# A fused Mamba, attention and expert kernel on one core: dt, B and C from one 40-column product, B repeated by DMA, softplus moved to ScalarE and GpSimd

## The chip, the cores and the metric

The kernel runs on 1 core of a Trainium2 chip, in fp32. The metric is the device time of one execution in microseconds. Before the change it is 15403.98 us, the median of 3 runs.

## What is computed

The input x has 32 samples of 128 channels x 64 sequences x 22 positions. Each sample goes through a Mamba block run forwards and backwards over the 22 positions, a fusing product and a layer norm, then an additive causal attention over the 1408 tokens, then a layer of 8 experts of which 2 are taken. The change is in the Mamba block, once per direction:

```python
xz = x @ in_w.T                                  # xi, z
xc = silu(conv_b + sum(xp[:, k:k+L, :] * conv_w[:, k] for k in range(4)))
dbl = xc @ xproj_w.T                             # 8 + 16 + 16 = 40 columns
dt, Bm, Cm = split(dbl, [8, 24])
dt = softplus(dt @ dt_w.T + dt_b)                # 256 channels
A = -exp(Alog)                                   # 256 x 16
h = exp(dt * A) * h + (dt * u) * B               # per position, state 256 x 16; u = xc
y = sum over the 16 states of h * C
y = (y + xc * D) * silu(z);  out = y @ out_w.T
```

## The kernel before

**Tiles and units.** A sample's 64 sequences are cut into 3 chunks of 22, 21 and 21 sequences (484 or 462 columns, the free dimension). A chunk in one direction is a unit: 6 units per sample (`UNITS`), 192 in all plus one that is computed ahead. The 256 channels x 16 states of a unit are spread over partitions as 16 groups (`NG`) of 16 channels x 8 states (`SS`), and each group has the two halves of the states (`NSH`) side by side. One group is a step K, so a sample has 96 steps.

**A step.** `exp` (ScalarE, L711, two per step) writes exp(dt * A) into PSUM. `dbu` (GpSimd, L671) writes DBU = (dt * u) * B. `scan` (VectorE, L1050, two per step) runs the recurrence over positions into HS. `con` (VectorE, L1061) writes HC = HS * C, where C lies in two PSUM banks repeated over the partitions. `add` (TensorE, L857) sums HC over the states with a selector matrix. `exp` and `dbu` read RR, which holds dt and dt * u of the group's 16 channels, each repeated 8 times over the partitions. DMA fills RR (L640) out of a buffer `hand` in HBM, and SyncE (the queue SP) issues it. RR and DBU have two buffers.

**Preparing a unit.** During the steps of unit u - 1, unit u is prepared: `x1`, `x2`, `x3` give XC (convolution on TensorE L869 to L870, tanh on ScalarE L729, product on VectorE L1082). `dt1` (TensorE, L884) is the product of XC with a matrix w_dt that already contains xproj and dt_w. `dt2` (VectorE) adds the bias (L1107) and writes the value clamped at 80 to SP (L1110). `e` (ScalarE, L735) is exp, `l` is ln(1 + .) (L741, with its own activation table, so one table load ahead of it and one behind it). `sp` (VectorE, L1115) takes the maximum of the two as softplus. `du` (GpSimd, L680) is dt * XC. `store` (L628) sends both to `hand`. `b1` (TensorE, L893) and `b2` (ScalarE, L748) give B repeated over the partitions, by a weight matrix w_bc that repeats each state's column 16 times. `c` (TensorE, L838) does the same for C, at the start of the unit itself, because its two PSUM banks are in use until the last `con` of the unit before.

**The order.** Every engine runs its jobs in a fixed order. `plan` lists all jobs of a loop body with an engine, an assumed duration in us, a due time in steps and the jobs that they follow, and `arrange` simulates them and hands out three shared PSUM banks. The loop body handles the steps of sample n together with the end of the attention and of the experts of sample n - 1 and the attention of sample n. It ends with a barrier of all engines. VectorE further does norms, expert products and copies; ScalarE does the attention's tanh (L760), which is its largest group.

## Time and profile before

| | |
|---|---|
| Time, median of 3 runs | 15403.98 us (15378.24 to 15405.87) |
| Profiled execution, its own time | 15424.69 us |
| Its span | 15423.0 us |
| Mean granted TensorE clock | 0.942 |
| VectorE busy | 13877.8 us, 90% |
| TensorE matmuls busy | 13418.6 us, 87% |
| ScalarE busy | 11227.7 us, 73% |
| GpSimd busy | 7674.7 us, 50% |
| DMA | 1751.31 MB, 114 GB/s |

Busy time counts the instructions of an engine; what is missing to the span is time in which it waited or had nothing to do. TensorE's matmuls are pipelined and their ends are modelled. "Releaser" is the instruction whose end let a waiting one start.

### The profile page before, as it was taken

What the parts mean: (1) busy time and instruction counts of PE and PEld (TensorE: products, weight loads), DVE (VectorE), ACT (ScalarE), POOL (GpSimd) and SP (SyncE); (2) the same over time, 40 slices, a digit from 0 to 9 for tenths busy, and PEclk for the clock granted to TensorE, in tenths of its full rate; (3) what the DMA queues carried; (4) which work ended last, traced back from release to release, by engine and by line L of the source; (5) the groups of instructions that cost most, each with busy time, mean ns of one, the idle gap of its engine ahead of it and who ended that gap; (6) DMA issues with size and microseconds to landing.
All of it is one profiled execution on the core that took longest, in us unless ns stands there. A gap on an engine that the chain in (4) does not pass through costs nothing. (4 is left out here: it accounts for less than half of the span.)

```text
span 15423.0 us, 205065 instructions
## 1 busy us (share of the span) xinstructions
PE 13418.6 (87%) x65468; PEld 5769.8 (37%) x65468; DVE 13877.8 (90%) x19364; ACT 11227.7 (73%) x20814; POOL 7674.7 (50%) x4170
## 2 busy tenths in 40 slices
PE   6888888888888888888888888888888888888888
PEld 2333333333333333333333333333333333333333
DVE  7998999998999999999999989999998999889995
ACT  4777777767777677777777777777777777677776
POOL 4544455444554455555555545555544555445552
PEclk8999999999999999999999999999999999999998
DMA  4433344434343434444443434434433334333441
GB/s 119 120 114 112 114 115 121 113 113 116 112 119 114 113 115 116 115 118 114 114 115 114 120 109 116 116 115 119 116 114 112 113 115 118 112 113 114 114 119 54
DMA packets 989144, 1751.31 MB, mean 114 GB/s; under 512 B 70426, under 2 KB 967107, under 8 KB 987972
## 3 DMA queue, kind: packets, MB, share of 16 engines
q1 hardware_dynamic: 987972, 1736.82, 39.5%
q8 instruction: 596, 9.76, 0.3%
q14 instruction: 576, 4.72, 0.1%
HBM read 1527.98 MB, written 208.61 MB: 113 GB/s over the span
## 5 line engine op out<-in xcount | busy, mean ns | idle before, releaser
L671 POOL TENSOR_TENSOR DBU<-RR,BR 128x924 f32<-128x924 f32 (+1 forms) x3072 | 6712.2, 2186 | 6199.2 <-DVE HS L1050 5866.4
L1050 DVE TENSOR_TENSOR_SCAN HS<-ps,DBU 128x484 f32<-128x484 f32 (+1 forms) x6144 | 6711.1, 1120 | 568.7 <-ACT ps L711 530.2
L760 ACT ACTIVATE THS<-GR,FC 128x384 f32<-128x384 f32 (+11 forms) x10752 | 5760.2, 597 | 314.5 <-PE ps L908 282.2
L711 ACT ACTIVATE ps<-RR,aneg 128x462 f32<-128x462 f32 (+1 forms) x6144 | 3840.9, 631 | 2442.1 <-DVE HS L1050 2031.1
L1061 DVE TENSOR_TENSOR HC<-HS,ps 128x924 f32<-128x924 f32 (+1 forms) x3072 | 3467.3, 1130 | 287.5 <-PE ps L838 126.3
L857 PE MATMUL ps<-HC,sel 128*32 128x484 f32 (+1 forms) x12288 | 2933.3, 599 | 196.8 <-DVE HC L1061 196.3
L908 PE MATMUL ps<-THS,w2b 128*32 128x512 f32 (+8 forms) x21504 | 2652.3, 510 | 326.5 <-ACT THS L760 313.7
L857 PEld LDWEIGHTS ps<-HC,sel 128*32 128x32 f32 x12288 | 713.6, 114 | 1936.6 <-issue 1428.7
L869 PE MATMUL ps<-XP,w_conv 128*128 128x462 f32 (+1 forms) x3088 | 1406.5, 599 | 26.1 <-DVE G L1095 20.4
L908 PEld LDWEIGHTS ps<-THS,w2b 128*32 128x32 f32 x21504 | 548.4, 111 | 1604.8 <-ACT THS L760 869.9
L838 PE MATMUL ps<-XC,w_bc 128*128 128x462 f32 (+1 forms) x1536 | 861.7, 718 | 272.8 <-issue 193.0
L869 PEld LDWEIGHTS ps<-XP,w_conv 128*128 128x128 f32 x3088 | 577.3, 197 | 767.0 <-issue 684.9
L991 PE MATMUL ps<-ew,X3T 128*128 128x512 f32 x1408 | 796.7, 649 | 68.9 <-DVE PR L1238 28.9
L884 PE MATMUL ps<-XC,w_dt 128*128 128x462 f32 (+1 forms) x1544 | 706.2, 580 | 61.1 <-DVE XC L1082 34.0
L729 ACT ACTIVATE TH<-ps 128x462 f32<-128x462 f32 (+1 forms) x772 | 426.1, 552 | 422.9 <-PE ps L870 159.5
L893 PE MATMUL ps<-XC,w_bc 128*128 128x462 f32 (+1 forms) x1544 | 701.5, 581 | 31.5 <-ACT GR L787 25.1
L1004 PE MATMUL ps<-ident,PR 128*128 128x128 f32 x5632 | 703.6, 280 | 0.0
L680 POOL TENSOR_TENSOR SP<-DT,XC 128x462 f32<-128x462 f32 (+1 forms) x386 | 502.9, 1319 | 386.6 <-DVE DT L1115 386.6
L1004 PEld LDWEIGHTS ps<-ident,PR 128*128 128x128 f32 x5632 | 676.6, 197 | 0.0
L929 PEld LDWEIGHTS ps<-XH,ET 128*128 128x128 f32 x4224 | 524.6, 197 | 314.6 <-issue 119.0
L929 PE MATMUL ps<-XH,ET 128*128 128x129 f32 x4224 | 573.9, 287 | 73.3 <-DVE ET L1122 39.2
L838 PEld LDWEIGHTS ps<-XC,w_bc 128*128 128x128 f32 x1536 | 360.6, 247 | 711.0 <-issue 711.0
(138 smaller groups left out, 12551.9 us busy)
## 6 DMA issues: line engine op xcount, KB each, us to landing
RR<-hand SPq DMA_DIRECT2D x4096, 231.0 KB
RR<-hand SPq DMA_DIRECT2D x2056, 242.0 KB
hand<-DT SPq DMA_DIRECT2D x128, 462.0 KB, 6.1
hand<-SP SPq DMA_DIRECT2D x128, 462.0 KB, 6.3
hand<-DT SPq DMA_DIRECT2D x65, 484.0 KB, 2.9
hand<-SP SPq DMA_DIRECT2D x65, 484.0 KB, 2.9
XL<-in_x SPq DMA_DIRECT2D x33, 704.0 KB, 4.7
XB<-in_x SPq DMA_DIRECT2D x64, 256.0 KB, 5.7
```

The source lines that it names most:

```text
L671: pool.tensor_tensor(DBU[:, K % 2, :, 0:w], RR[:, K // 2 % 2, 1, g % 2, 0:w].unsqueeze(1).broadcast_to([P, NSH, w]), BR[:, u % 2, :, 0:w], ...
L711: act.activation(ps[:, DA_BANK + j, 0:w].rearrange("p (s v) -> p s v", v=V)[:, :, 1:V], RR[:, K // 2 % 2, 0, g % 2, 0:w].rearrange("p (s v ...
L760: act.activation(THS[:, t % RING, 0:L], GR[:, a:a + L], ACT.Tanh, bias=FC[:, 16 * it + 4 * q + r:16 * it + 4 * q + r + 1]).then_inc(th_att, 1)
L838: last = pe.matmul(ps[:, C_BANK + j, 0:w], w_bc[:, d, k, NSH + j, :], XC[:, u % 2, k, 0:w], start=(k == 0), stop=(k == H2 - 1))
L857: last = pe.matmul(ps[32 * t:32 * t + 32, Y_BANK, 0:w], sel[:, par, :], HC[:, (2 * b + i) % NHC, j, 0:w], start=False, stop=(2 * r + i) % ...
L869: pe.matmul(o, w_conv[:, d, t, h * P:(h + 1) * P], taken(d, c, t), start=(t == 0), stop=False)
L908: pe.matmul(ps[32 * q:32 * q + 32, S, 0:L], w2b[:, r, :], THS[:, (t + q) % RING, 0:L], start=(r == 0), stop=(r == 3), skip_group_check=Tru ...
L929: last = pe.matmul(ps[:, A, 0:P + 1], ET[:, jt * P:(jt + 1) * P], XH[:, jt, :], start=(jt == 0), stop=(jt == it))
L991: pe.matmul(ps[:, A, 0:4 * P], X3T[:, k * P:(k + 1) * P], ew[:, 4 * e:4 * e + 4, :].rearrange("p e n -> p (e n)"), start=True, stop=True). ...
L1004: pe.matmul(o, PR[:, e, :], ident[:, :], start=False, stop=False)
L1050: dve.tensor_tensor_scan(HS[:, K % 2, j, 0:w], ps[:, DA_BANK + j, 0:w], DBU[:, K % 2, j, 0:w], 0.0, ALU.mult, ALU.add).then_inc(scan_done, 1)
L1061: dve.tensor_tensor(HC[:, K % NHC, :, 0:w], HS[:, K % 2, :, 0:w], ps[:, C_BANK:C_BANK + NSH, 0:w], ALU.mult).then_inc(hc_done, 1)
```

## The change

One product with 40 output columns (`cp1`, weights `w_cp`) gives dt (8 rows), B (16 rows) and C (16 rows) of a unit. ScalarE copies it to an SBUF tile CP (`cp2`), whose 41st row is ones. `dt1` is now a product of CP with an unfused w_dt that has the bias as its last row. B is stored from CP to HBM (`bs`, 16 rows) and read back repeated over the partitions (`bl`, two DMAs). `c` multiplies CP with a 0/1 selector, one matmul per half instead of two. Softplus becomes relu(x) + ln(1 + exp(-|x|)): absolute value and Relu by ScalarE out of PSUM (`dt2`), the sum by GpSimd (`sp`). The clamp goes. The setup gets 16 selects and 3 memsets more on GpSimd and two loads that wait for them. Core of the diff:

```diff
-                        add(("dt1", u, h), "pe", 1.9, at + 6 + h, ("x3", u, 1), old and ("store", u - 1, 1) or None,
-                            h and ("dt1", u, 0) or None, frees=("dt2", u, h))
-                        add(("dt2", u, h), "dve", 0.9, at + 7 + h, ("dt1", u, h))
-                        add(("e", u, h), "act", 0.58, at + 8 + 0.2 * h, ("dt2", u, h), h and ("e", u, 0) or None)
-                        add(("sp", u, h), "dve", 0.57, at + 9 + 0.2 * h, ("l", u))
-                        add(("du", u, h), "pool", 1.2, at + 9.5 + 0.2 * h, ("sp", u, h), h and ("du", u, 0) or None)
-                        add(("b1", u, h), "pe", 1.9, at + 10 + h, ("x3", u, 1), h and ("b1", u, 0) or None,
-                            not first and u >= 2 and ("dbu", NG * (u - 1) - 1) or None, frees=("b2", u, h))
-                        add(("b2", u, h), "act", 0.56, at + 10.5 + h, ("b1", u, h))
+                        add(("dt1", u, h), "pe", 0.95, at + 7.2 + h, ("cp2", u), h and ("dt1", u, 0) or None,
+                            frees=("dt2", u, h))
+                        add(("dt2", u, h), "act", 1.1, at + 7.6 + h, ("dt1", u, h), h and ("dt2", u, 0) or None,
+                            old and ("store", u - 1, 1) or None)
+                        add(("e", u, h), "act", 0.58, at + 8.8 + 0.2 * h, ("dt2", u, h), h and ("e", u, 0) or None)
+                        add(("sp", u, h), "pool", 1.3, at + 9.6 + 0.2 * h, ("l", u), h and ("sp", u, 0) or None)
+                        add(("du", u, h), "pool", 1.3, at + 10 + 0.2 * h, ("sp", u, h), h and ("du", u, 0) or None)
...
-                    add(("l", u), "act", 3.0, at + 8.5, ("e", u, 1))
+                    add(("cp1", u), "pe", 1.9, at + 6, ("x3", u, 1), frees=("cp2", u))
+                    add(("cp2", u), "act", 0.55, at + 6.6, ("cp1", u), not first and ("c", u - 1) or None,
+                        old and ("dt1", u - 1, 1) or None, old and ("bs", u - 1) or None)
+                    add(("bs", u), "sp", 1.0, at + 7.5, ("cp2", u), not first and u >= 2 and ("dbu", NG * (u - 2)) or None)
+                    add(("bl", u), "sp", 3.0, at + 11.5, ("bs", u), not first and u >= 2 and ("dbu", NG * (u - 1) - 1) or None)
+                    add(("l", u), "act", 3.0, at + 9, ("e", u, 1))
...
+                        if what == "bs":
...
+                            sp.wait_ge(cp_ready, u - U0 + 1)
+                            if not first and u >= 2:
+                                sp.wait_ge(dbu_done, NG * (u - 2) + 1)
+                            sp.dma_start(hand_b[u % 2, :, 0:w], CP[RANK:RANK + STATE, 0:w]).then_inc(st_b, 16)
+                        if what == "bl":
...
+                            sp.wait_ge(st_b, 16 * (u - U0 + 1))
+                            if not first and u >= 2:
+                                sp.wait_ge(dbu_done, NG * (u - 1))
+                            for j in range(NSH):
+                                sp.dma_start(BR[:, u % 2, j, 0:w],
+                                             hand_b[u % 2, SS * j:SS * (j + 1), 0:w].unsqueeze(1).broadcast_to([SS, DL, w])
+                                             ).then_inc(ld_b[u % 2], 16)
...
+                        if what == "sp":
...
+                            pool.wait_ge(sp_ready, H2 * (u - U0) + h + 1)
+                            pool.tensor_tensor(DT[:, h, 0:w], DT[:, h, 0:w], SP[:, h, 0:w], ALU.add).then_inc(dt_done, 1)
...
+                            act.activation(CP[0:CPN, 0:w], ps[0:CPN, bank_of[("cp1", u)], 0:w], ACT.Copy).then_inc(cp_ready, 1)
...
+                            act.activation(SP[:, h, 0:w], o, ACT.Abs)
+                            act.activation(DT[:, h, 0:w], o, ACT.Relu).then_inc(dt_in, 1)
...
-                            act.activation(SP[:, h, 0:w], SP[:, h, 0:w], ACT.Exp).then_inc(e_done, 1)
+                            act.activation(SP[:, h, 0:w], SP[:, h, 0:w], ACT.Exp, scale=-1.0).then_inc(e_done, 1)
...
                             for j in range(NSH):
-                                for k in range(H2):
-                                    last = pe.matmul(ps[:, C_BANK + j, 0:w], w_bc[:, d, k, NSH + j, :], XC[:, u % 2, k, 0:w],
-                                                     start=(k == 0), stop=(k == H2 - 1))
-                                last.then_inc(c_ready, 1)
+                                pe.matmul(ps[:, C_BANK + j, 0:w], sel_c[:, j, :, :].rearrange("p s l -> p (s l)"),
+                                          CP[:, 0:w], start=True, stop=True).then_inc(c_ready, 1)
...
-                            dve.tensor_scalar(DT[:, h, 0:w], ps[:, bank_of[("dt1", u, h)], 0:w], dtb[:, d, h:h + 1], None,
-                                              ALU.add).then_inc(dt_in, 1)
-                            dve.wait_ge(dt_in, i + 1)
-                            dve.tensor_scalar(SP[:, h, 0:w], DT[:, h, 0:w], 80.0, None, ALU.min).then_inc(tm_ready, 1)
...
-                            dve.tensor_tensor(DT[:, h, 0:w], DT[:, h, 0:w], SP[:, h, 0:w], ALU.max).then_inc(dt_done, 1)
```

## Rows read from the trace of the kernel before

**Rows 1.** Head of the page: span, busy us and share of each engine.

```profile
span 15423.0 us, 205065 instructions
...
PE 13418.6 (87%) x65468; PEld 5769.8 (37%) x65468; DVE 13877.8 (90%) x19364; ACT 11227.7 (73%) x20814; POOL 7674.7 (50%) x4170
```

**Rows 2.** Groups of VectorE by line: busy us, mean ns | idle before, releasers.

```profile
L1050 DVE TENSOR_TENSOR_SCAN HS<-ps,DBU 128x484 f32<-128x484 f32 (+1 forms) x6144 | 6711.1, 1120 | 568.7 <-ACT ps L711 530.2 <-POOL DBU L671 37.3
L1061 DVE TENSOR_TENSOR HC<-HS,ps 128x924 f32<-128x924 f32 (+1 forms) x3072 | 3467.3, 1130 | 287.5 <-PE ps L838 126.3 <-issue 89.7 <-DVE HS L1050 1.7
...
L1110 DVE TENSOR_SCALAR SP<-DT 128x462 f32<-128x462 f32 (+1 forms) x386 | 357.9, 927 | 13.2
L1107 DVE TENSOR_SCALAR DT<-ps,dtb 128x462 f32<-128x462 f32 (+1 forms) x386 | 266.1, 689 | 2.5 <-PE ps L884 2.5
L1115 DVE TENSOR_TENSOR DT<-DT,SP 128x462 f32<-128x462 f32 (+1 forms) x386 | 254.7, 700 | 3.8 <-ACT SP L741 2.6
...
L1146 DVE SCALAR_TENSOR_TENSOR YN<-OB,rs,lnw 128x128 f32<-128x128 f32 x352 | 223.7, 692 | 1.1 <-POOL rs L692 1.1
```

**Rows 3.** Stretches: length, busy us per engine, granted clock, DMA share, GB/s.

```profile
7240.00:7320.00 80.00, 74.67 (x400) 32.54 (x397) 75.43 (x91) 63.37 (x119) 41.70 (x22) 1.00 0.45 123
7400.00:7480.00 80.00, 64.32 (x315) 27.30 (x307) 73.65 (x113) 51.84 (x106) 42.14 (x25) 0.91 0.38 111
...
7145.00:7618.00 473.00, 413.33 (x2044) 177.45 (x2044) 432.55 (x603) 350.30 (x650) 240.32 (x130) 0.95 0.41 115
```

**Rows 4.** Single lines: duration ns min/median/max, first and last start.

```profile
L838 PE MATMUL ps<-XC,w_bc x1536: 548/569/1177, 93.8 to 15156.9; 128*128 128x462 f32 x128, 128*128 128x484 f32 x64
...
L1110 DVE TENSOR_SCALAR SP<-DT x386: 401/414/2007, 68.3 to 15196.2; 128x462 f32<-128x462 f32 x128, 128x484 f32<-128x484 f32 x65
...
L1146 DVE SCALAR_TENSOR_TENSOR YN<-OB,rs,lnw x352: 327/340/2393, 266.9 to 15238.6; 128x128 f32<-128x128 f32 x176
```

**Rows 5.** Groups of TensorE by line.

```profile
L838 PE MATMUL ps<-XC,w_bc 128*128 128x462 f32 (+1 forms) x1536 | 861.7, 718 | 272.8 <-issue 193.0 <-DVE HC L1061 58.3 <-PEq L1271 21.5
...
L884 PE MATMUL ps<-XC,w_dt 128*128 128x462 f32 (+1 forms) x1544 | 706.2, 580 | 61.1 <-DVE XC L1082 34.0 <-DVE DT L1107 26.5 <-ACT X L811 0.6
...
L893 PE MATMUL ps<-XC,w_bc 128*128 128x462 f32 (+1 forms) x1544 | 701.5, 581 | 31.5 <-ACT GR L787 25.1 <-DVE ET L1122 6.5
```

**Rows 6.** Order of time at a body's start: start us, us, instruction [idle before].

```profile
7149.33 2.22 DVE L1050 TENSOR_TENSOR_SCAN HS<-ps,DBU 128x484 f32<-128x484 f32 x2 [4.60 <-ACT ps L711]
...
7149.94 5.13 PE L838 MATMUL ps<-XC,w_bc 128*128 128x484 f32 x8 [5.99 <-issue]
...
7155.18 1.16 DVE L1061 TENSOR_TENSOR HC<-HS,ps 128x968 f32<-128x968 f32 x1 [3.62 <-PE ps L838]
```

**Rows 7.** Groups of ScalarE by line.

```profile
L741 ACT ACT_TABLE_LOAD x193 | 247.6, 1283 | 3.4
...
L748 ACT ACTIVATE BR<-ps 128x462 f32<-128x462 f32 (+1 forms) x386 | 207.8, 547 | 6.7 <-PE ps L893 5.3
```

**Rows 8.** Groups of GpSimd by line.

```profile
L671 POOL TENSOR_TENSOR DBU<-RR,BR 128x924 f32<-128x924 f32 (+1 forms) x3072 | 6712.2, 2186 | 6199.2 <-DVE HS L1050 5866.4 <-issue 255.4 <-DMA RR<-hand 40.5
L680 POOL TENSOR_TENSOR SP<-DT,XC 128x462 f32<-128x462 f32 (+1 forms) x386 | 502.9, 1319 | 386.6 <-DVE DT L1115 386.6
```

**Rows 9.** Order of time around one du, GpSimd and VectorE.

```profile
7120.64 2.75 POOL L680 TENSOR_TENSOR SP<-DT,XC 128x484 f32<-128x484 f32 x2 [0.60 <-DVE DT L1115]
7126.42 2.17 POOL L671 TENSOR_TENSOR DBU<-RR,BR 128x924 f32<-128x924 f32 x1 [3.04 <-DVE HS L1050]
...
7124.15 2.13 DVE L1050 TENSOR_TENSOR_SCAN HS<-ps,DBU 128x462 f32<-128x462 f32 x2 [1.99 <-ACT ps L711]
```

**Rows 10.** DMA queue of the page: packets, MB, share of 16 engines.

```profile
q1 hardware_dynamic: 987972, 1736.82, 39.5%
```

**Rows 11.** Waits of the queue SP at the stores; their landing.

```profile
SPq L628 <- DVE DT L1115: 627.3, 100, 30.9
...
DMA to landing us min/median/max: 2.7/5.9/8.4
```

More of the change, by code:

```diff
@@ L436, in plan @@
                         add(("dbu", K), "pool", 2.15, K - 0.5, K >= 2 and ("scan", K - 2, 1) or None, K and ("dbu", K - 1) or None,
-                            fresh and ("load", K // 2, 1) or None, *([("b2", u, j) for j in range(NSH)] if u else []))
+                            fresh and ("load", K // 2, 1) or None, u and g == 0 and ("bl", u) or None)
                         for j in range(NSH):
@@ L443, in plan @@
                     for u in range(UNITS):
[L444 removed]
+                        add(("c", u), "pe", 1.9, NG * u - 0.5, u and ("con", NG * u - 1) or None, u and ("cp2", u) or None)
                         for r in range(NG // 2):
@@ L655, in _ @@
                                 sp.wait_ge((ld_dt, ld_du)[k][j], 32 * (1 if first else NG // 4 * UNITS))
+                        for j in range(2):
+                            if any(u % 2 == j for u in ahead):
+                                sp.wait_ge(ld_b[j], 16 * NSH * len([u for u in ahead if u % 2 == j]))
                 @block.gpsimd
@@ L741, in _ @@
                                 act.activation(SP[:, h, 0:w], SP[:, h, 0:w], ACT.Ln, bias=1.0).then_inc(sp_ready, 1)
-                        if what == "b2":
-                            _, u, j = key
-                            c, d, w = unit(u)
-                            act.wait_ge(b_ps, NSH * (u - U0) + j + 1)
-                            if not first and u >= 2:
-                                act.wait_ge(dbu_done, NG * (u - 1))
-                            act.activation(BR[:, u % 2, j, 0:w], ps[:, bank_of[("b1", u, j)], 0:w], ACT.Copy).then_inc(b_ready, 1)
                         if what == "th":
@@ L877, in _ @@
                                       stop=True).then_inc(z_ps, 1)
+                        if what == "cp1":
+                            u = key[1]
+                            c, d, w = unit(u)
+                            b = claim(key)
+                            pe.wait_ge(xc_ready, H2 * (u - U0 + 1))
+                            for k in range(H2):
+                                last = pe.matmul(ps[0:CPN, b, 0:w], w_cp[:, d, k, :], XC[:, u % 2, k, 0:w],
+                                                 start=(k == 0), stop=(k == H2 - 1))
+                            last.then_inc(cp_ps, 1)
                         if what == "dt1":
@@ L881, in _ @@
                             b = claim(key)
[L882 to L895 removed]
+                            pe.wait_ge(cp_ready, u - U0 + 1)
+                            pe.matmul(ps[:, b, 0:w], w_dt[:, d, h * P:(h + 1) * P], CP[:, 0:w], start=True,
+                                      stop=True).then_inc(dt_ps, 1)
                         if what == "score":
```

110 lines of the change are left out of this document (56 added, 54 removed).

## The prediction

> **What bounds the kernel now.** I read the page's shares of the engines first. VectorE is busy 13877.8 of 15423.0 us, TensorE 13418.6, ScalarE 11227.7 and GpSimd 7674.7 [rows 1]. That leaves VectorE 1545 us idle in all, so VectorE sets the pace. TensorE's 87% is matmuls that overlap, with a time for each that stretches with the clock, and it comes second.
>
> Next came the groups of VectorE by line. Two groups that the change leaves alone, the scans and the products HC, take 6711.1 and 3467.3 us [rows 2]. What they wait for is in the same rows: the scans 530.2 us for ScalarE's exponentials (L711) and only 37.3 us for GpSimd's DBU, and HC 126.3 us for the C product of TensorE (L838), with 89.7 us more that are put down to issue. So no other engine holds VectorE up by more than 3 to 4% of the span. One pass of the loop body lasts 473 us, of which VectorE is busy 432.6 [rows 3]. It is a steady state, repeated 32 times, and the sum can be made over the whole span.
>
> **The sum.** Durations are those of the profiled execution (15424.7 us; the median of the runs shown is 15403.98, 21 us lower).
>
> Removed from VectorE: the bias add (L1107, 266.1 us), the clamp at 80 (L1110, 357.9 us) and the max of softplus (L1115, 254.7 us) [rows 2]. Together 878.7 us, in the order of the engine that sets the pace. VectorE has other work ready nearly always, so I count all of it: -879. The bound on the small side is that a part of it becomes idle time, which the terms below price. The clamp deserves a look: its median is 414 ns, yet its mean is 927 and its longest 2007 [rows 2, 4]. The long ones last about as long as one GpSimd instruction. I read it as waiting for GpSimd inside the instruction; it goes away altogether, so its 198 us of waiting (386 x 513 ns) go too.
>
> TensorE: per unit the kernel issues 8 matmul records each for C, dt and B (1536, 1544 and 1544 records) [rows 5]. After the change C has 4, dt 4, B none, and the new 40-column product 4. The new product has the same 462 columns of XC as input, so I price it as its neighbours, an estimate since no row has this shape. Half of 861.7 + 706.2 + 701.5 goes: 1135 us. Most of that lies beside VectorE's work. What shows is the C product at the start of a body: the 8 matmuls start at 7149.94 and take 5.13 us, the scans beside them are done at 7151.55, and HC starts at 7155.18 after 3.62 us of waiting [rows 6]. With 4 matmuls it would start some 2.6 us earlier, 83 us in 32 bodies. Of the 89.7 us put down to issue in front of HC I take a third, 32 us, since C is also half as long between units. Together -115, with 0 and -216 as bounds. For the rest of the relief of TensorE (ET, PR and the gate also wait for it) I take -50, with 0 and -150 as bounds.
>
> ScalarE: two more reads of PSUM per half, absolute value and Relu, 772 in all; a copy CP, 193; less 386 copies of B. A PSUM read of 128x462 costs 547 ns [rows 7]. So (772 + 193 - 386) x 0.547 = +317 us, 11228 to 11545. The 193 loads of the table for the logarithm stay, as do the loads behind them [rows 7]. If absolute value or Relu needed a load of its own, it would be 1.283 us x 193 = 248 us more for each. The scans wait 530 us for ScalarE already; the added 317 us can show by nothing or in full. ScalarE's work between two exponentials is mostly filled in where it waits for VectorE, so I take a third: +105.
>
> GpSimd: 386 additions of 128x462 on the two SBUF tiles, like those of L680 (1319 ns) [rows 8]: +509 us, 7675 to 8184. Its cover is GpSimd's own idle time, half the span. But they all come at one place per unit. In the trace the two products L680 take 2.75 us together from 7120.64, the next DBU starts at 7126.42 and idles 3.04 us first, and the scan at 7124.15 waits for ScalarE, not for GpSimd [rows 9]. Four operations instead of two take 5.4 us and use up 2.7 of these 3.04 us. Where the cover holds the cost is nothing; where it is gone in every unit it is 5.4 us of block less the 2.7 us by which a step (473 / 96 = 4.9 us) exceeds a DBU (2.19), 2.7 x 192 = 520 us. I take about a fifth: +100.
>
> GpSimd's longer share also lengthens the VectorE operations that wait for it. L1146, the largest of them that stays, has a mean of 692 ns against a median of 340 [rows 2, 4], so 352 x 0.352 = 124 us of waiting. GpSimd's share rises from 0.50 to 0.56, an eighth: 16 us, and about half of that again for smaller lines: +25, bounds 0 and 60.
>
> The new transfers: B goes out as 16 rows (30 KB) and comes back as 2 x 231 KB, where a unit moves 9.0 MB now (1736.8 MB in 193 units), so 5% more on DMA engines that are 39.5% taken [rows 10]. Data arrive late only for 40.5 us in front of GpSimd's DBU [rows 8]. B is asked for some four steps of 5 us before its first DBU. Cost 0, plus what the queue rival says. CP adds a step to the chain from XC to the stores (4 matmul records of some 0.58 us, a copy of 0.55 us), likewise with steps in hand. The first body has no such cover, and I add +10 for it and for the setup (16 more selects and 3 memsets on GpSimd, two late loads), which lie mostly behind the parameter loads.
>
> Sum: 15425 - 879 - 115 - 50 + 105 + 100 + 25 + 10 = 14,621; less the 21 us to the median, **14,600 us**, 5.2% less.
>
> **Two rules that speak against it.** The trace has the PSUM read of ScalarE at 547 ns for 128x462 and VectorE's L1107, also from PSUM, at 689 [rows 2, 7]. The Trainium skill, page "ScalarE: Activation LUTs", section "Rules for kernel authors", advises VectorE for relu, max and add; by that rule the edit would be a loss on the engine's own time. For fp32 from PSUM the rows say the opposite, and what counts here is which engine has room. For GpSimd the trace has 1319 ns (L680) against 700 ns (L1115) for a two-input operation of the same size. The Trainium skill, "GPSIMD Engine Reference", section "4.1 Engine selection", calls GpSimd about 2x slower there; by that rule, the trace agrees. If the order made the longer time show in full, it would be the GpSimd rival below.
>
> **The rivals.**
> GpSimd's block becomes the wait: four operations in a row in front of a DBU, and the scans wait for GpSimd. It costs 520 instead of 100: **15,020**. For it: the step needs a DBU each 4.9 us, and GpSimd can only be two steps ahead. Against: only 37.3 us of such waits now [rows 2].
> ScalarE becomes a second bound: all 317 us show, and the stall of the scans grows by a part of itself: 14,600 + 212 + 80 = **14,890**. For it: this wait is the largest that VectorE has. Against: ScalarE would be at 79%.
> TensorE's clock falls because it has less to do: in a stretch of 80 us with TensorE busy 64.3 us the granted clock is 0.91, with 74.7 us it is 1.00 [rows 3], and a matmul of L838 takes 1.18 us instead of 0.55 to 0.57 where TensorE starts again after a body's end, and 0.95 is the mean of the whole body [rows 3, 4]. At 0.88 in place of the body's 0.95, TensorE's remaining 12,280 us would grow by 8%, 980 us, and give back nearly all of its relief; if a third shows, **14,930**. Against: VectorE's shorter time raises TensorE's share again, (13419 - 1135) / 14,600 = 84% against 87%.
> Slower than before: SP's queue. Its instructions keep their order. The store of B waits for the CP copy and the reload waits until the store has landed; the landing of the present stores is 2.7 to 8.4 us, 5.9 in the middle [rows 11]. Behind it stand the loads RR of the next steps. These are issued when a buffer comes free and have about two steps, 10 us, of slack less their own landing. If that slack is gone, each unit loses its 5.9 us, 193 x 5.9 = 1140 us, against a gain of 804: **15,740**. It turns the sign once more than 4.2 us per unit show. Against: SP already waits 30.9 us in one go for a store in places without harm to ScalarE or GpSimd [rows 11].
>
> **How the numbers follow.** Chances: the forecast with its terms within their bounds 0.62, GpSimd's block 0.13, ScalarE 0.12, the clock 0.05, SP's queue in full 0.05, and 0.03 for a changed order that happens to eat the gain. The range reaches from 14,400 (all of ScalarE's and GpSimd's additions hidden, 14,600 - 205) to 15,050, which holds the first three rivals. That leaves out the queue and parts of the others, about 0.15. Faster 0.92, within 0.2% (about what a measurement of this kernel can tell) 0.02, slower 0.06.
>
> **What the profile after would show.** VectorE busy near 13,000 us with L1107, L1110 and L1115 gone, and idle time still 1400 to 1700 us. ScalarE near 11,550, TensorE near 12,300, GpSimd near 8200. HC's wait for the C product below 60 us. A wait of the scans for DBU of several hundred us would be the GpSimd rival, one for L711 above 800 us the ScalarE rival, loads RR in front of ScalarE or GpSimd above 200 us the queue. I would be wrong if VectorE's idle time grew by as much as its busy time fell.

## The result, and the profile after

The change makes the kernel slower: the median is 15490.62 us (15447.38 to 15519.36, 20 runs) against 15431.97 us for the kernel before (20 runs beside it), a ratio of 1.0042 with a 95% interval of 1.0032 to 1.0051. The forecast was 14,600 us in a range of 14,400 to 15,050.

The head of the page after, to hold against [rows 1]: span, then busy us, share and instructions of each engine.

```profile
span 15484.7 us, 200740 instructions
...
PE 13057.5 (84%) x63148; PEld 5446.8 (35%) x63148; DVE 12982.9 (84%) x18198; ACT 11436.0 (74%) x21393; POOL 8054.9 (52%) x4575
```

VectorE lost 894.9 us of work, as forecast, and the span grew by 61.7 us. So its idle time went from 1545 to 2502 us, and the question is where these 957 us come from. TensorE lost 361 us of busy time instead of the 1135 that the removed records were worth, mainly since the mean granted clock fell from 0.942 to 0.899: in the whole trace TensorE was busy at the lower of its two clock levels for 1558 us before and for 2641 us after.

Groups of VectorE after, by line: busy us, mean ns, then the idle time before them with its releasers. L1094 is the scan, L1105 HC, L1218 the last norm's output X3, L1172 the product YN (before: [rows 2]).

```profile
L1094 DVE TENSOR_TENSOR_SCAN HS<-ps,DBU 128x484 f32<-128x484 f32 (+1 forms) x6144 | 6720.4, 1121 | 1254.7 <-ACT ps L746 1210.2 <-POOL DBU L701 38.2
L1105 DVE TENSOR_TENSOR HC<-HS,ps 128x924 f32<-128x924 f32 (+1 forms) x3072 | 3469.6, 1130 | 149.7 <-PE ps L885 42.8 <-issue 24.3 <-DVE HS L1094 6.6
...
L1218 DVE TENSOR_SCALAR X<-T,mv,rs 128x128 f32<-128x128 f32 x352 | 218.0, 679 | 116.3 <-DMA out<-X 114.0 <-POOL rs L727 2.2
L1172 DVE SCALAR_TENSOR_TENSOR YN<-OB,rs,lnw 128x128 f32<-128x128 f32 x352 | 158.5, 509 | 1.1 <-POOL rs L727 1.1
```

The scans' wait for ScalarE (L746 is the exponential of a step) went from 530.2 to 1210.2 us: 680 of the 957. Their wait for GpSimd stayed at 38.2 (37.3 before). HC's wait for the C product shrank from 126.3 + 89.7 to 42.8 + 24.3. X waits 114.0 us until its earlier contents have been sent out, against 12.3 us before. The rest is spread over other lines: three of them wait 130 us longer for ScalarE, and those that wait for TensorE do so some 190 us longer.

ScalarE after, by line (before: [rows 7]): the table load for the logarithm, the Relu, the absolute value, and the copy to CP.

```profile
L796 ACT ACT_TABLE_LOAD x193 | 247.6, 1283 | 3.5
...
L785 ACT ACTIVATE DT<-ps 128x462 f32<-128x462 f32 (+1 forms) x386 | 215.7, 559 | 0.0
L784 ACT ACTIVATE SP<-ps 128x462 f32<-128x462 f32 (+1 forms) x386 | 215.1, 557 | 131.8 <-PE ps L938 131.8
...
L775 ACT ACTIVATE CP<-ps 40x462 f32<-40x462 f32 (+1 forms) x193 | 105.0, 544 | 14.1 <-PE ps L930 14.1
```

TensorE after, by line (before: [rows 5]): the sum over states, the C product, the dt product and the 40-column product.

```profile
L903 PE MATMUL ps<-HC,sel 128*32 128x484 f32 (+1 forms) x12288 | 3231.9, 651 | 402.9 <-DVE HC L1105 401.7
...
L885 PE MATMUL ps<-CP,sel_c 41*128 41x462 f32 (+1 forms) x768 | 512.8, 804 | 410.9 <-issue 242.5 <-DVE HC L1105 135.3 <-PEq L1297 33.1
L938 PE MATMUL ps<-CP,w_dt 41*128 41x462 f32 (+1 forms) x772 | 422.6, 630 | 48.5 <-ACT CP L775 47.5 <-ACT X L859 0.8 <-ACT DT L785 0.2
...
L930 PE MATMUL ps<-XC,w_cp 128*40 128x462 f32 (+1 forms) x772 | 345.8, 571 | 14.7 <-DVE XC L1126 11.5
```

At their shortest the three new forms take 547 to 551 ns, as the old ones do (548 to 550 ns). But L903, which the change does not touch, now takes 651 ns on average instead of 599, and the C product 804 instead of 718.

GpSimd after, by line (before: [rows 8]): DBU, the new sum, and dt * XC.

```profile
L701 POOL TENSOR_TENSOR DBU<-RR,BR 128x924 f32<-128x924 f32 (+1 forms) x3072 | 6711.3, 2186 | 6214.0 <-DVE HS L1094 5764.8 <-issue 294.3 <-DMA RR<-hand 118.8
L708 POOL TENSOR_TENSOR DT<-DT,SP 128x462 f32<-128x462 f32 (+1 forms) x386 | 449.7, 1184 | 75.3 <-ACT SP L796 75.2
L715 POOL TENSOR_TENSOR SP<-DT,XC 128x462 f32<-128x462 f32 (+1 forms) x386 | 449.1, 1186 | 0.0
```

**The block of ScalarE.** One place in the steady state, in order of time (start us, us, engine, line, instruction). ScalarE computes the two exponentials of softplus (L790), loads a table, computes two logarithms (L796), loads the other table, and only then comes to the exponentials of the next step (L746), which the scan waits for.

```profile
7456.81 1.11 DVE L1094 TENSOR_TENSOR_SCAN HS<-ps,DBU 128x462 f32<-128x462 f32 x1
7457.04 1.09 ACT L790 ACTIVATE SP<-SP 128x462 f32<-128x462 f32 x2
...
7457.95 1.12 DVE L1105 TENSOR_TENSOR HC<-HS,ps 128x924 f32<-128x924 f32 x1
...
7458.14 1.28 ACT L796 ACT_TABLE_LOAD   x1
...
7459.44 1.07 ACT L796 ACTIVATE SP<-SP 128x462 f32<-128x462 f32 x2
...
7460.52 1.28 ACT L816 ACT_TABLE_LOAD   x1
7461.82 0.69 ACT L816 ACTIVATE EX<-ps,b2c 128x512 f32<-128x512 f32 x1
7462.41 1.18 ACT L746 ACTIVATE ps<-RR,aneg 128x441 f32<-128x441 f32 x2
...
7463.16 2.13 DVE L1094 TENSOR_TENSOR_SCAN HS<-ps,DBU 128x462 f32<-128x462 f32 x2 [4.09 <-ACT ps L746]
```

From 7457.04 to 7462.41 ScalarE has nothing for the scans, and VectorE idles 4.09 us. Of the six such blocks in this body, five are followed by a stall of 3.6 to 5.0 us. The same block in the kernel before, ScalarE and then VectorE:

```profile
7115.79 1.28 ACT L741 ACT_TABLE_LOAD   x1
7117.09 1.10 ACT L741 ACTIVATE SP<-SP 128x484 f32<-128x484 f32 x2
7118.21 1.28 ACT L760 ACT_TABLE_LOAD   x1
7119.50 4.00 ACT L760 ACTIVATE THS<-GR,FC 128x384 f32<-128x384 f32 x8
7123.40 1.17 ACT L711 ACTIVATE ps<-RR,aneg 128x441 f32<-128x441 f32 x2
```

```profile
7113.22 1.92 DVE L1110 TENSOR_SCALAR SP<-DT 128x484 f32<-128x484 f32 x1
7115.06 1.10 DVE L1050 TENSOR_TENSOR_SCAN HS<-ps,DBU 128x462 f32<-128x462 f32 x1
...
7116.71 1.11 DVE L1050 TENSOR_TENSOR_SCAN HS<-ps,DBU 128x462 f32<-128x462 f32 x1
7117.74 0.61 DVE L1073 TENSOR_TENSOR G<-ps,G 128x462 f32<-128x462 f32 x1
7118.27 1.11 DVE L1061 TENSOR_TENSOR HC<-HS,ps 128x924 f32<-128x924 f32 x1
7119.29 1.84 DVE L1115 TENSOR_TENSOR DT<-DT,SP 128x484 f32<-128x484 f32 x2
7121.06 1.10 DVE L1061 TENSOR_TENSOR HC<-HS,ps 128x924 f32<-128x924 f32 x1
```

ScalarE keeps the scans waiting for longer here: no exponential starts between the table load at 7115.79 and 7123.40. Yet VectorE loses only 1.99 us [rows 9]. It is busy with the clamp (1.92 us) just before and with the maximum (1.84 us) inside the block, beside the gate and two HC. The work that the change removes stood here where VectorE would have waited anyway.

The whole trace says the same. For each of 192 units I take the time from the end of the last exponential of a step before the logarithm's table load to the end of the first one behind it. ScalarE starts no exponential of a step for 7.1 us on average before and for 7.4 us after, so the hole is nearly as long as it was. But VectorE idles 173 us in all of them before and 723 us after, and 495 of the 879 us of removed work stood in them.

**The clock.** Bursts of TensorE behind a block of ScalarE in the kernel after (its table load starts at 7390.71), then stretches of 2 us (columns as in [rows 3]; the third value from the end is the granted clock).

```profile
7395.15 1.07 PE L952 MATMUL ps<-THS,w2b 128*32 128x416 f32 x8 [1.20 <-ACT THS L808]
7398.55 1.94 PE L952 MATMUL ps<-THS,w2b 128*32 128x416 f32 x8 [2.33 <-ACT THS L808]
7402.48 0.98 PE L903 MATMUL ps<-HC,sel 128*32 128x462 f32 x2 [2.00 <-DVE HC L1105]
```

```profile
7395.00:7397.00 2.00, 1.07 (x8) 0.16 (x8) 1.25 (x2) 2.00 (x5) 2.00 (x3) 1.00 0.70 219
7397.00:7399.00 2.00, 0.45 (x4) 0.20 (x8) 1.97 (x2) 2.00 (x5) 1.56 (x2) 0.83 0.66 209
7399.00:7401.00 2.00, 1.49 (x8) 0.00 (x0) 1.89 (x3) 2.00 (x5) 1.19 (x1) 0.50 0.16 57
7401.00:7403.00 2.00, 0.52 (x4) 0.21 (x8) 1.97 (x3) 2.00 (x5) 1.64 (x1) 0.50 0.61 125
```

TensorE stood still for 1.20 us, worked for 1.07 us and stood still for 2.33 us. Between 7397 and 7399, before it went on at 7398.55, the granted clock fell from 1.00 to 0.50, the lower of the two levels (1.2 GHz). The gap of 2.00 us came only after the fall. Eight records of L952 take 1.07 us at 7395.15 and 1.94 us at 7398.55. With two levels, a mean of 0.942 is 12% of the span at the lower one and 0.899 is 20%. This is one place; whether such gaps are what lowers the mean is tested below.

### The profile page after: what moved, and what is told of

Read it like the earlier page. It is cut to its first block and busy times, and to the rows that moved or that the text cites. A ratio compares the mean times of both kernels' runs of the same rounds, so it can differ in the third digit from the quotient of the medians.

```text
span 15484.7 us, 200740 instructions
## 1 busy us (share of the span) xinstructions
PE 13057.5 (84%) x63148; PEld 5446.8 (35%) x63148; DVE 12982.9 (84%) x18198; ACT 11436.0 (74%) x21393; POOL 8054.9 (52%) x4575
## 5 line engine op out<-in xcount | busy, mean ns | idle before, releaser
L1094 DVE TENSOR_TENSOR_SCAN HS<-ps,DBU 128x484 f32<-128x484 f32 (+1 forms) x6144 | 6720.4, 1121 | 1254.7 <-ACT ps L746 1210.2
L808 ACT ACTIVATE THS<-GR,FC 128x384 f32<-128x384 f32 (+11 forms) x10752 | 5830.6, 601 | 547.8 <-PE ps L952 530.8
L746 ACT ACTIVATE ps<-RR,aneg 128x462 f32<-128x462 f32 (+1 forms) x6144 | 3844.7, 631 | 2257.3 <-DVE HS L1094 1736.1
L1105 DVE TENSOR_TENSOR HC<-HS,ps 128x924 f32<-128x924 f32 (+1 forms) x3072 | 3469.6, 1130 | 149.7 <-PE ps L885 42.8
L903 PE MATMUL ps<-HC,sel 128*32 128x484 f32 (+1 forms) x12288 | 3231.9, 651 | 402.9 <-DVE HC L1105 401.7
L952 PE MATMUL ps<-THS,w2b 128*32 128x512 f32 (+9 forms) x21504 | 2756.1, 534 | 478.4 <-ACT THS L808 412.7
L903 PEld LDWEIGHTS ps<-HC,sel 128*32 128x32 f32 x12288 | 759.2, 122 | 2332.2 <-issue 1583.5
L952 PEld LDWEIGHTS ps<-THS,w2b 128*32 128x32 f32 x21504 | 582.8, 114 | 1759.3 <-ACT THS L808 1030.9
L885 PE MATMUL ps<-CP,sel_c 41*128 41x462 f32 (+1 forms) x768 | 512.8, 804 | 410.9 <-issue 242.5
L973 PE MATMUL ps<-XH,ET 128*128 128x129 f32 x4224 | 647.7, 310 | 104.5 <-DVE ET L1148 99.8
L973 PEld LDWEIGHTS ps<-XH,ET 128*128 128x128 f32 x4224 | 587.4, 219 | 341.2 <-DVE ET L1148 146.3
L1264 DVE TENSOR_TENSOR PR<-ps,LP 128x512 f32<-128x512 f32 x704 | 474.2, 681 | 156.8 <-PE ps L1035 99.5
L727 POOL TENSOR_TENSOR rs<-va,mhalf 128x4 f32<-128x4 f32 (+1 forms) x288 | 276.6, 960 | 504.2 <-DVE va L1082 497.6
L962 PE MATMUL ps<-ident,EX 128*128 128x128 f32 x2112 | 415.6, 314 | 113.9 <-POOL EX L721 54.8
L816 ACT ACTIVATE EX<-ps,b2c 128x384 f32<-128x384 f32 (+3 forms) x672 | 393.6, 586 | 158.8 <-PE ps L952 158.4
```

The lines of the kernel that those rows point to most:

```text
L746: act.activation(ps[:, DA_BANK + j, 0:w].rearrange("p (s v) -> p s v", v=V)[:, :, 1:V], RR[:, K // 2 % 2, 0, g % 2, 0:w].rearrange("p (s v ...
L808: act.activation(THS[:, t % RING, 0:L], GR[:, a:a + L], ACT.Tanh, bias=FC[:, 16 * it + 4 * q + r:16 * it + 4 * q + r + 1]).then_inc(th_att, 1)
L885: pe.matmul(ps[:, C_BANK + j, 0:w], sel_c[:, j, :, :].rearrange("p s l -> p (s l)"), CP[:, 0:w], start=True, stop=True).then_inc(c_ready, 1)
L903: last = pe.matmul(ps[32 * t:32 * t + 32, Y_BANK, 0:w], sel[:, par, :], HC[:, (2 * b + i) % NHC, j, 0:w], start=False, stop=(2 * r + i) % ...
L952: pe.matmul(ps[32 * q:32 * q + 32, S, 0:L], w2b[:, r, :], THS[:, (t + q) % RING, 0:L], start=(r == 0), stop=(r == 3), skip_group_check=Tru ...
L973: last = pe.matmul(ps[:, A, 0:P + 1], ET[:, jt * P:(jt + 1) * P], XH[:, jt, :], start=(jt == 0), stop=(jt == it))
```

## The experiments

Each ratio is to the kernel before, run beside it on the same chip; the changed kernel stands at 1.0042. To compare two experiments I divide their ratios.

### The two halves of the change

The product part alone: softplus is put back on VectorE, with CP, B's transfers and the C selector kept.

```diff
+ (VectorE) DT = ps + 0.0; SP = min(DT, 80); ... DT = max(DT, SP)
- (ScalarE) SP = Abs(ps); DT = Relu(ps)      - (GpSimd) DT = DT + SP
```

> The product, B and C part of the change alone; bias add, clamp and max stay on VectorE. Theory H (ScalarE's softplus block with its two table loads stops the scans, and the removed VectorE work used to stand in that hole): this part takes nothing out of the hole, shortens the C product, so 0.5 to 1.5% faster than before. Theory C (TensorE's clock falls because it has fewer matmuls): clock near 0.90 here too and no gain or a loss of up to 1%. Theory Q (B's transfers in the queue SP make the other transfers late): 1 to 3% slower than before.

Measured: 15748.27 us, ratio 1.0190 (1.0168 to 1.0211), clock 0.901. The half that I had forecast to win 165 us loses 1.9%. Theory H misses. Theory C has the clock right, but the loss is larger than it allowed; the size fits theory Q alone, which the runs without B's transfers, below, speak against. Two lines of VectorE in it, the maximum and L1159, which reads a sum of the attention out of PSUM and whose wait grew the most (L1130 before: 53.0 us idle):

```profile
L1144 DVE TENSOR_TENSOR DT<-DT,SP 128x462 f32<-128x462 f32 (+1 forms) x386 | 461.7, 1235 | 2.6 <-ACT SP L781 2.6
...
L1159 DVE TENSOR_SCALAR rc<-ps 128x1 f32<-128x1 f32 x352 | 52.9, 150 | 207.5 <-PE ps L958 207.4
```

The maximum lasts 1235 ns on average where it lasted 700 [rows 2], 207 us in all. It is an operation on two SBUF tiles, and here it falls beside a DBU of GpSimd; the pair at one place, GpSimd and then VectorE:

```profile
7095.84 2.15 POOL L701 TENSOR_TENSOR DBU<-RR,BR 128x924 f32<-128x924 f32 x1 [3.07 <-DVE HS L1079]
...
7096.83 2.21 DVE L1144 TENSOR_TENSOR DT<-DT,SP 128x462 f32<-128x462 f32 x2
```

The two maxima take 2.21 us together; 0.6 us before their end is just after the DBU's end at 7097.99, so I read the first as held up until the DBU was done. The other long ones agree: all 190 maxima over 0.85 us started beside an instruction of GpSimd and ended 0.49 to 0.52 us after its end. The full change does not have this instruction on VectorE, so the run overstates what the product part costs there. By how much is not shown: the span grew by 306 us, but VectorE's busy time by 104 in all, as other lines became shorter, and its idle time by 202. The scans and HC wait less than before (543 us where it was 569, and 121 where it was 288); others wait more, for TensorE (L1159) and for ScalarE.

The softplus part alone: product, B and C as before, bias given to the two activations.

```diff
+ act.activation(SP[:, h, 0:w], o, ACT.Abs, bias=dtb[:, d, h:h + 1])
+ act.activation(DT[:, h, 0:w], o, ACT.Relu, bias=dtb[:, d, h:h + 1]).then_inc(dt_in, 1)
```

> The softplus part alone (absolute value and Relu on ScalarE with the bias, sum on GpSimd); product, B and C as before. Theory H: VectorE loses 880 us of work and gains nearly as much idle time in front of the scans; ratio to before 0.99 to 1.02. Theory C: clock stays at 0.94, 3 to 5% faster than before. Theory Q: 3 to 5% faster than before.

Measured: 15373.44 us, ratio 0.9950 (0.9933 to 0.9967), clock 0.945. VectorE loses 820 us of work and the kernel wins 0.5%. Its scans:

```profile
L1066 DVE TENSOR_TENSOR_SCAN HS<-ps,DBU 128x484 f32<-128x484 f32 (+1 forms) x6144 | 6697.6, 1119 | 1056.6 <-ACT ps L717 970.6 <-POOL DBU L672 73.2
```

Their wait for ScalarE is 970.6 us, 440 more than before. The clock has no part in this: it is as before. VectorE idles 725 us around the logarithm blocks, counted as above, where it idled 173: this is the block's effect by itself, and theory H's range holds it.

### The table loads

In both kernels tanh replaces the logarithm, so that no table is changed (other values for softplus).

```diff
-  act.activation(SP[:, h, 0:w], SP[:, h, 0:w], ACT.Ln, bias=1.0).then_inc(sp_ready, 1)
+  act.activation(SP[:, h, 0:w], SP[:, h, 0:w], ACT.Tanh).then_inc(sp_ready, 1)
```

> The changed kernel with tanh in place of the logarithm, which needs no other activation table: 386 table loads of 1.28 us go (the values of softplus are other ones). Theory H: the hole shrinks by more than half, 400 to 800 us faster than the changed kernel, the scans' wait for ScalarE falls from 1210 to below 700 us. Theories C and Q: ScalarE has idle time, at most 150 us faster.

> The same replacement in the kernel before. Theory H: VectorE's own softplus work covers a large part of the loads, so only 100 to 350 us faster than before, clearly less than the same edit gives the changed kernel. If table loads cost the same in both kernels, they are not what ate the gain.

Measured: changed kernel 0.9769 (0.9749 to 0.9790), kernel before 0.9942 (0.9921 to 0.9963). The same 386 table loads, 495 us of ScalarE, are worth 2.7% to the changed kernel (0.9769 / 1.0042), some 420 us, and 0.6% to the one before, some 90 us, a little under the 100 to 350 expected. Without them the change would be worth 1.7% (0.9769 / 0.9942). So the loads were nearly covered before and are not covered after. The scans' wait fell to 794 us in the changed kernel, not below 700 as theory H had it, and the clock stayed at 0.900 although the block was shorter.

### TensorE's count and the transfers

The changed kernel with each matmul on CP, dt and C issued twice.

```diff
+ for again in range(2):   # around each of the three products; the second writes the same result
```

> The changed kernel with each matmul on CP, dt and C issued twice (the second writes the same result again), so TensorE has as many records as before, in the same order. Theory C (the fewer matmuls let the clock fall, and that costs): the clock returns to 0.93 or more and the kernel is as fast as the changed one or up to 1% faster, in spite of 1000 us more of matmuls. Theory H (ScalarE's block): the added work can only cost; 0.3 to 2% slower than the changed kernel, whatever the clock does.

Measured: 16145.56 us, ratio 1.0459 (1.0434 to 1.0485), clock 0.900.

```profile
PE 13979.6 (87%) x65460; PEld 5914.7 (37%) x65460; DVE 13004.7 (81%) x18198; ACT 11468.4 (71%) x21393; POOL 8056.3 (50%) x4575
```

```profile
L1110 DVE TENSOR_TENSOR HC<-HS,ps 128x924 f32<-128x924 f32 (+1 forms) x3072 | 3469.3, 1130 | 501.3 <-issue 245.8 <-PE ps L886 180.3
```

TensorE is 922 us busier than in the changed kernel and the kernel is 4.2% slower, some 640 us. So TensorE's work can cost time: about 0.7 us for each us added here. More than half of it comes where the doubled C product stands in front of HC (L1110 in this run), whose wait rose from 149.7 to 501.3 us, so this is the price of these places and not of all of TensorE's work. Both theories miss, C by the sign and H by the size. And the number of records alone does not bring the clock back.

The changed kernel without the store and reload of B, BR holding a constant (B's values are left out):

```diff
- sp.dma_start(hand_b[...], CP[RANK:RANK + STATE, 0:w])    - sp.dma_start(BR[...], hand_b[...])  x2
- the waits on st_b and ld_b
```

> The changed kernel without the store and the reload of B and without the waits on them; BR holds a constant, all else and the order stay. Theory Q (queue SP): 1 to 3% faster than the changed kernel, and the waits of ScalarE and GpSimd for RR (104 and 119 us) vanish. Theory H: at most 0.5% faster.

Measured: 15556.18 us, ratio 1.0077 (1.0053 to 1.0100), clock 0.892. Without the transfers it is not faster but 0.35% slower. The waits for RR did not vanish either (76 us of ScalarE, 128 of GpSimd), so they are not due to B's transfers. The transfers cost the changed kernel nothing; the queue theory falls. Why it is slower I cannot say; its scans wait as long as before (1227 us) and its clock is lower still.

### The place of the block

In the plan the logarithm block follows the second exponential of the unit's 12th step; then with the block's assumed 3.0 us set to the traced 5.0.

```diff
- add(("l", u), "act", 3.0, at + 9, ("e", u, 1))
+ add(("l", u), "act", 3.0, at + 9, ("e", u, 1), not first and ("exp", NG * (u - 1) + 11, 1) or None)
```

> The changed kernel, but in the plan the logarithm block follows the second exponential of the 12th step of the unit, so that two scans and one HC lie behind ready exponentials when the block starts. Theory H: the scans' wait for ScalarE falls by 2 to 3 us per unit, 300 to 600 us, the kernel is 1 to 4% faster than the changed one and faster than before. Theories C and Q: no more than 0.5% faster; the clock or the transfers stay as they are.

> The same with the block's assumed duration at 5.0 us in place of 3.0, as the trace has it (two table loads, two logarithms). Theory H: as good as or better than with 3.0, since the plan then puts VectorE's other work beside the block. Theories C and Q: no change.

Measured: 1.0017 (1.0006 to 1.0028) and 1.0019 (1.0008 to 1.0029). Faster than the changed kernel by 0.25% and 0.23%, not by 1 to 4%. The scans' wait fell only to 1097 and 1191 us. The expectation was missed. In the first of the two VectorE's idle time around the blocks did fall, from 723 to 454 us, but the copy ET then waits 150 us longer for TensorE: giving the block another place alone does not bring its time back.

### The shape of the matmuls

The hint came from the start of a body. Granted clock in stretches of 4 us, before and then after, while TensorE does the C product and goes on to the 128x128 products of L940 (L984 after):

```profile
7149.00:7153.00 4.00, 3.06 (x4) 1.51 (x5) 2.22 (x2) 4.00 (x9) 2.97 (x2) 0.50 0.53 174
7153.00:7157.00 4.00, 4.00 (x24) 2.85 (x23) 1.82 (x2) 2.01 (x4) 0.87 (x1) 0.97 0.50 147
```

```profile
7200.00:7204.00 4.00, 3.57 (x5) 1.22 (x5) 2.22 (x2) 4.00 (x8) 2.30 (x2) 0.50 0.51 168
7204.00:7208.00 4.00, 4.00 (x23) 4.00 (x23) 3.30 (x3) 2.38 (x5) 1.74 (x2) 0.60 0.44 128
```

Before, the clock is up (0.97) in the second stretch. After, it is still 0.60 there, although TensorE is busy for longer. One difference is that the C product has 41 rows after and 128 before. So the new matmuls are padded to the full array with zeros: the same count, length and result.

```diff
- w_cp [P, DIRS, H2, 40]   w_dt [41, ...]   sel_c [41, ...]   CP [41, CW]
+ w_cp [P, DIRS, H2, 128]  w_dt [128, ...]  sel_c [128, ...]  CP [128, CW]
```

> The changed kernel with the same matmuls on all 128 rows and 128 output columns: w_cp, w_dt and the C selector padded with zeros, CP with ones, so the result and the count and length of matmuls are the same. Theory S (new: the clock falls since the matmuls of 40 columns and 41 rows do not hold it up as the old ones of 128x128 did): clock back at 0.93 to 0.95, 1.5 to 3% faster than the changed kernel. Theory C (fewer matmuls, whatever their shape): clock stays at 0.90, time as the changed kernel within 0.3%. Theory H: time as the changed kernel within 0.3%.

> Only the rows padded to 128 (dt and C products), the first product keeps 40 columns. Theory S: most of the gain of the full padding if rows matter (the C and dt products), else nothing, and then columns do. Theories C and H: time as the changed kernel within 0.3%.

Measured: 0.9993 (0.9983 to 1.0002), clock 0.903, and with the rows alone 0.9989 (0.9979 to 0.9999), clock 0.903. Padding the rows gives 0.5%; padding the columns gives nothing. That is a third of what theory S asked for, and the clock comes back by 0.004 of 0.043. So shape is a real but small part of the clock's fall, and theories C and H, which asked for no change, miss as well.

Padding and the block's move together:

> Full padding and the logarithm block behind the second exponential of the 12th step. Theories S and H together: gains add, 2 to 4% faster than the changed kernel, the fastest so far. Theory S alone: as the full padding; theory H alone: as the block's move alone (1.0017 of before).

Measured: 15191.15 us, ratio 0.9839 (0.9821 to 0.9856), clock 0.924. The two edits alone give 0.5% and 0.25% on the changed kernel, together 2.0%. So they act on each other, and the clock, 0.903 and 0.902 with either alone, is 0.924 with both. How they do is not shown: around the blocks VectorE idles 454 us with the pair as with the move alone.

The move in the softplus part alone:

> The softplus part alone with the logarithm block behind that exponential. Theory H: 0.3 to 2% faster than the softplus part alone (0.995 of before). If it is not, the place of the block is not what costs, only that VectorE has nothing to do beside it or that TensorE holds it up elsewhere.

Measured: 15232.80 us, ratio 0.9871 (0.9852 to 0.9891), clock 0.946; 0.8% better than without the move. The scans' wait for ScalarE fell from 971 to 849 us.

### What was still open in the product part

The product part alone, padded:

> The product part alone, its matmuls padded to 128 rows and 128 columns. Theory S (shape): gains at least 0.5% on the product part alone (1.019 of before), up to all of the 1.9% if shape is the whole cause. Theory C (fewer matmuls) and theory O (the order that the plan makes with the longer chain): stays at 1.015 to 1.02.

Measured: 1.0118 (1.0102 to 1.0135), clock 0.903. Shape gives 0.7% here, as theory S had it; theories C and O miss. The maximum still lasts 1241 ns.

The kernel before, in its own order, with one of the two matmuls of each accumulation of C, dt and B (half of each sum is left out):

```diff
- for k in range(H2): last = pe.matmul(..., w_dt[:, d, k, ...], XC[:, u % 2, k, 0:w], start=(k == 0), stop=(k == H2 - 1))
+ last = pe.matmul(..., w_dt[:, d, h, ...], XC[:, u % 2, h, 0:w], start=True, stop=True)     (C and B alike)
```

> The kernel before in its own order, with only one of the two matmuls of each accumulation of C, dt and B (half of the sum is left out of those values): the same 12 records per unit less as the change, all of 128x128. Theory C: the clock falls to 0.90 to 0.92 and the gain is below 0.5%. Theory O or S: the clock stays at 0.93 to 0.95 and the kernel is 1 to 4% faster, since doubling the records cost 4%.

Measured: 15314.09 us, ratio 0.9924 (0.9908 to 0.9941), clock 0.923. Both theories miss: the clock falls by 0.019 for the missing work alone, all of it in full-array matmuls and with the old order, and 0.8% remains of the gain. TensorE's busy time fell by 604 us, not by 1000 or more. Here less work for TensorE meant more of its work at the lower level: 2106 us busy there instead of 1558. And 604 us less of its work gave 0.8%, some 120 us, or 0.2 us for each us, where the doubling had cost 0.7.

The kernel before with the block moved:

> The kernel before with the logarithm block behind the second exponential of the 12th step. Theory H: less to win than with VectorE's softplus work gone, at most 0.5% faster. If it gains 1% or more too, the block cost the same in both kernels and does not explain why the 880 us did not show.

Measured: 1.0111 (1.0094 to 1.0128), clock 0.939. Slower, but not by the mechanism that it was to test. Its maximum of softplus:

```profile
L1115 DVE TENSOR_TENSOR DT<-DT,SP 128x462 f32<-128x462 f32 (+1 forms) x386 | 445.4, 1193 | 2.6 <-ACT SP L741 2.6
```

It takes 191 us more than before [rows 2], and the span grew by 188. The move put it beside a DBU. So this run says nothing on how much of the block was covered.

The product part alone with B by its old product and no transfer:

> The product part alone, but B by its old product from XC and ScalarE's copy, so no transfer of B; dt and C from CP. Theory Q or O through the transfers: 1% or more faster than the product part alone. Theories S and C: slower or the same as the product part alone (1.019 of before), since 8 records per unit come back.

Measured: 1.0207 (1.0190 to 1.0224), clock 0.919. The same as the product part alone within the intervals: B's transfers cost no more than the old product and its two copies, which came back for them (420 us of TensorE's busy time).

B and C by the new route (padded), dt by its old fused product straight from XC. In the plan the 40-column product, its copy and the store of B are also due some three steps later:

> B and C by the 40-column product, CP, transfer and selector, padded to 128; dt by its old fused product straight from XC, softplus on VectorE. Theory L (the chain over CP delays dt and reorders ScalarE and TensorE): below 1.005 of before, at least 0.7% faster than the padded product part alone (1.0118). If the chain of dt is not it: stays at 1.010 to 1.017, and only the order around C, B or chance is left.

> The same with the new softplus (bias in the activations) and the logarithm block behind the second exponential of the 12th step. Theory L with H: 0.970 to 0.980 of before, faster than the fastest so far (0.984). Otherwise 0.983 to 0.995.

Measured, with softplus on VectorE: 1.0111 (1.0089 to 1.0134), clock 0.923. No gain over 1.0118, so theory L falls for this variant, although the clock is 0.923 where it was 0.903. The clamp and the maximum last 1197 and 1114 ns in it, 264 us more than before, which is more than its loss of 1.1%. With the new softplus and the moved block: 15028.08 us, ratio 0.9748 (0.9725 to 0.9771), clock 0.941, the fastest of all, faster than both kernels.

```profile
span 15020.9 us, 202113 instructions
...
PE 12693.8 (85%) x63928; PEld 5452.4 (36%) x63928; DVE 13146.3 (88%) x18202; ACT 11469.2 (76%) x21393; POOL 8061.2 (54%) x4575
```

```profile
L1098 DVE TENSOR_TENSOR_SCAN HS<-ps,DBU 128x484 f32<-128x484 f32 (+1 forms) x6144 | 6737.3, 1121 | 1022.5 <-ACT ps L749 918.1 <-POOL DBU L704 100.0
```

It has VectorE's short list of the change, a clock as before, and the scans' wait at 918 us. Around the logarithm blocks VectorE idles 173 us, as in the kernel before. Against the same version with dt over CP (0.9839) it gains 0.9% and lies in the range of theory L with H; dt's way and the later place of the 40-column product changed together, so which of them gives it is open.

## Why the prediction was wrong

**The removed 879 us: the first step that failed.** The size was right (895 us less on VectorE), and counting it whole was wrong. I wrote that VectorE "has other work ready nearly always". The trace of before has a place where it has not, the block of table loads, and 495 of the 879 us stood there. 957 us of idle time came back, 680 of them in front of the scans and 550 around the block. With that my own sign of being wrong, an idle time that grows by as much as the busy time falls, is met.

**ScalarE, +105 with 317 as the upper end: the same step from the side of the wait.** I bounded the cost by the work that ScalarE gains (208 us, as it came out: 11227.7 to 11436.0). The wait grew by 680, to 1210 us, past the 800 that I had set as the sign of the ScalarE rival, whose 14,890 us were too low as well. What counts is the long stretch once per unit in which ScalarE serves no scan, and how much VectorE has to do meanwhile. The table loads, which I had put down as unchanged, went from a worth of 0.6% to one of 2.7%. The softplus part by itself gave 0.5% instead of the some 4% of my terms (879 less 105, 100 and 25, of 15,425).

**TensorE, -165, and the clock rival at 0.05: the second step that failed.** HC's wait shrank by 149 us where I had 115 (216 to 67 us): that sub-term was right. But I held TensorE to be second and its relief harmless, and the clock fell to 0.899, near the 0.88 of the rival. The remaining records, priced at 12,283 us, took 13,057: 774 us more. Of these some 540 are the clock: half of the 1083 us that TensorE was busy longer at the lower level. What 774 us cost is only bounded: at the 0.2 us of the halved products and the 0.7 us of the doubled ones for each us it is an estimated 150 to 540 us of time. Against the rival I had argued that TensorE's share of the span would be 84%; it is 84%, and the clock fell all the same. The runs show two causes of the fall: less work (0.942 to 0.923 in the old order) and 41 rows instead of 128 (0.899 to 0.903, 0.5 to 0.7% of time). Gaps behind ScalarE's block are not shown as a third: the softplus part alone has the stalls and a clock of 0.945, the product part alone does not have them and stands at 0.901, and without the table loads it is 0.900. With dt straight from XC it was 0.923 against 0.903, by its four more records per unit or by the order. The causes do not add up simply, and I cannot give each its part of the whole.

The Trainium skill, page "TensorE: Matmul & The Clock Gate", section "Why this matters for your kernels", advises to leave TensorE no idle gaps between bursts of matmuls, so that the throughput does not drop mid-kernel. By that advice, one place of the trace agrees in direction: the fall between 7397 and 7399 lies in a gap of 2.33 us. The mean clock of the runs above does not follow the stalls.

**GpSimd, +100.** The wait of the scans for DBU is 38.2 us: its block of four operations is covered. The term was too high, its rival did not occur. **Contention, +25:** L1146's mean fell to 509 ns (L1172) while X's rose from 434 to 679 (132.4 to 218.0 us in all): near zero in sum (+20 us). But the run of the product part alone shows the price that I did not name: the mean of an operation of VectorE on two SBUF tiles went from 0.70 to 1.24 us when its place moved. The page "VectorE: DVE Perf Modes" of the Trainium skill, section "Two Vector instructions with no wait between them", says that the second read interface to SBUF is shared with GpSimd. The trace agrees: the maximum, with two SBUF inputs, took up to 2.69 us beside GpSimd, while the scans and HC, which have one input in PSUM, changed their means by at most 2 ns between the kernel before, the changed one and the softplus part alone.

**The queue, 0.** Late loads showed in 104 us of ScalarE (3.5 before) and 119 us of GpSimd (40.5 before), and X waited 102 us more for its output transfer. But leaving B's transfers out made nothing faster and left these waits of ScalarE and GpSimd at 76 and 128 us. Right in size.

What stays open: why the kernel without B's transfers is slower than with them, and what the product part's loss is made of beyond the maximum, shape and clock; the other order of instructions is the rival that no run tests by itself.

## What to carry to other kernels

Before you take work off the busiest engine, find the places where its partners serve it nothing for several us, and count as gain only the removed work that stands outside them. The share of a second engine (TensorE's 87% here) does not tell what its work costs: doubling a part of it and halving it do, and here they gave two prices, 0.7 and 0.2 us for each us. Its clock can take back a relief: it fell from 0.942 to 0.923 when work was taken away. Measure edits together too: the block's move gave 0.25% and the padding 0.5% alone, and the pair 2%.

## What the runs showed of the hardware

- The granted clock was 0.923 instead of 0.942 when 12 of the 24 records per unit of C, dt and B were left out in the same order, and 0.903 instead of 0.899 when 41 rows were padded to 128; padding the output columns too (40 to 128) made no further difference (0.903, and a time ratio of 0.9993 against 0.9989).
- A change of table in this kernel is 1.28 us of load, and the next activation starts 1.30 us after the load does (7458.14 to 7459.44; the median over the loads of each kernel is 1.30 us too). The Trainium skill, "ScalarE: Activation LUTs", section "What ACT_TABLE_LOAD costs", gives 2.66 us with a drain; the row has no such drain between the two, so the measurement decides for 1.30.
- In the product part alone, VectorE's maximum over two SBUF tiles of 462 or 484 fp32 took 0.60 us at the least, 2.69 at the most and 1.24 on average; each of its 190 long ones (over 0.85 us) ended 0.49 to 0.52 us after the end of a GpSimd instruction that ran when it started.
- 604 us less of TensorE's work in full-array matmuls, in the same order, gave 0.8% of time, and 922 us more of it, in 41-row and 40-column matmuls, cost 4.2%.
